# VectorE clips one of nine distance tiles itself in the deformable loop of a four-layer convolution block

## The chip, the cores and the metric

The kernel runs on one core of one Trainium2 chip. The metric is the device time of one execution in microseconds (us), the median of several runs. Times below are us unless marked ns.

## The reference

The input is `x`, 8 images of 32 channels and 128 x 128 pixels. Four layers follow one another, each `x = x + layer(_gn(x))` with a group normalisation `_gn`: a spectral convolution (FFT, mixing of 32 x 32 modes, inverse FFT), a graph convolution, a deformable convolution and a 3 x 3 convolution. The change lies in the third, whose core is this:

```python
def dsc_axis(x, offset, weight, axis):
    ...
    if axis == 'x':
        ix = wb + off
        iy = jnp.broadcast_to(hb, off.shape)
    else:
        iy = hb + off
        ix = jnp.broadcast_to(wb, off.shape)
    s = grid_sample_zeros(x, ix, iy)
    return jnp.einsum('bchwk,ock->bohw', s, weight)
...
out_x = dsc_axis(x, offset_x, dscx_w, 'x')
out_y = dsc_axis(x, offset_y, dscy_w, 'y')
out = jnp.concatenate([out_standard, out_x, out_y], axis=1)
out = conv2d(out, fus_w, None, padding=0)
return jax.nn.relu(batchnorm(out, fus_bn_g, fus_bn_b))
```

For each of nine taps a line of the image is sampled at a shifted, fractional place, between its two neighbours. Along one line that is a product with a matrix of hats, `max(0, 1 - |distance|)`.

## The kernel before

The program is a row of stages (spectral, graph convolution, depth convolution, offsets, deformable, last convolution) with barriers between them. The change is in the stage `deformable` (L1311 on), which takes the time from about 1975 to 4386 us of the profiled span. It works through 8 images of 64 steps each: in the first half of an image (m = 0 to 31) the lines lie along one axis, in the second half (m = 32 to 63) along the other. Image 0, a loop over images 1 to 6 two at a time, and image 7 are written out step by step, and each engine has its own list; semaphores alone join the lists.

A step has nine taps in three groups i = 0, 1, 2 of three tiles each, every tile 128 x 512. Its work is done two steps ahead (`ahead(b, m, 2)`), so T, the buffer of hats, has two halves:

- PE, `spreads` (L1611): three matmuls spread the sampling places of a group over 128 partitions, giving signed distances. Two go to `ps_a` (for i = 1 to two banks of `ps_z`), the third to the single bank `ps_d`. The third waits for `d_read`, which says that VectorE has read the bank's last content.
- ScalarE, `distances` (L1486): absolute values of the first two tiles of a group, 1024 columns in one pass, to T.
- VectorE, `near` (L1515): absolute value of the third tile, 512 columns from `ps_d` to T, by clearing the sign bit. It raises `d_read`.
- POOL, `hats` (L1442): once both have written a group, it clips the three tiles, 1536 columns, to 0 to 1 in place in T and raises `hat_p`. A hat is 1 minus the clipped distance: the weights `Z` hold the minus, and `read_o` adds the sum of the line, `S`.
- PE, `make_z` (L1637): the image's line times the weights of all nine taps, to `ps_z`; ScalarE and VectorE (`read_z`, L1520) copy it to Zs.
- PE, `apply` (L1659): 12 matmuls per group multiply Zs with the clipped tiles into `ps_o`. It waits for `hat_p` of its group.

VectorE's list of a step is: `near` 0; in the first half of an image `keep` (L1537), the copy of a line that PE has transposed (`turn`, L1648); `near` 1; `read_o` (L1526 or L1530), the step's result; `near` 2; `read_z`. Then follows, in steps 10 to 17 of each half, `normalise` (L1544), an eighth of the next half's image from SBUF to SBUF; in steps 18 to 25 `line_sums` (L1549); and in every third step from m = 4 to 25 `stats` (L1559) of the image before. POOL has, beside the clips, `finish` (L1452), an addition of 512 columns in every third step from m = 2 to 23. PE's list of a step is `apply` 0, `spreads` 0, `apply` 1, `turn`, `spreads` 1, `apply` 2, `spreads` 2, `make_z`, where spreads and make_z belong to step m + 2.

Of the kernel before, what the change touches and what calls it, by code (L numbers as in the profile page):

```python
# [9 lines left out]
I32 = mybir.dt.int32  # L10
ALU = mybir.AluOpType
# [27 lines left out]
def alone(eng, passed):  # L39

    eng.sem_inc(passed, 1)  # L41
# [1269 lines left out]
def deformable(nc, sems, images, GS, up, off, line, wt, uy, u, st):  # L1311
# [9 lines left out]
    with Stage(nc, sems, "df") as s:  # L1321
        IX = s.sb("ix", [P, PX], BF16)
        X = [s.sb(f"x{a}", [P, PX // 4]) for a in range(2)]
        T = s.sb("t", [P, 2, K9, 512])
# [7 lines left out]
        ps_d, ps_o = s.ps("d", [P, 512]), s.ps("o", [P, 512])  # L1332
        passed, ones, lined = s.sem("passed"), s.sem("ones"), s.sem("lined")
        x_in, ix_in = [s.sem(f"x_in{a}") for a in range(2)], [s.sem(f"ix_in{c}") for c in range(NI)]
        xn, xr, s_full, s_read = (s.sem(n) for n in ("xn", "xr", "s_full", "s_read"))
        a_full, a_read, d_full, d_read, hat_p = (s.sem(n) for n in ("a_full", "a_read", "d_full", "d_read", "hat_p"))
        z_full, zd_read, za_read = s.sem("z_full"), s.sem("zd_read"), s.sem("za_read")
        applied, o_read, turned, kept = (s.sem(n) for n in ("applied", "o_read", "turned", "kept"))
        u_in, uy_out, uy_in, u_out = (s.sem(n) for n in ("u_in", "uy_out", "uy_in", "u_out"))
# [1 line left out]
        ST = 2 * LINES  # L1341
# [6 lines left out]
        def images_in_turn(eng, image):  # L1348
            image(0, 0, True)
            with eng.Fori(0, (B - 2) // 2) as i:  # L1350
                for k in (1, 2):
                    image(2 * i + k, k % 2, True)
            image(B - 1, (B - 1) % 2, False)

        def ahead(b, m, by):
            return (b, m + by) if m + by < ST else (b + 1, m + by - ST)

        with s.block() as block:
# [75 lines left out]
            @block.gpsimd  # L1434
            def _(g):
                def hats(b, m, i):
                    g.wait_ge(a_read, 3 * (ST * b + m) + i + 2)
                    alone(g, passed)
                    g.wait_ge(d_read, 3 * (ST * b + m) + i + 2)
                    alone(g, passed)  # L1440
                    t = T[:, m % 2, 3 * i:3 * i + 3].rearrange("p k n -> p (k n)")
                    g.tensor_scalar(t, t, 1.0, 0.0, ALU.min, ALU.max).then_inc(hat_p, 1)  # L1442

                def finish(b, par, c):
                    r = slice(SC * c * W, SC * (c + 1) * W)
                    if c == 0:
                        g.wait_ge(uy_in, 64 * (b + 1))
                        alone(g, passed)
                    g.wait_ge(o_read, ST * b + LINES + SC * (c + 1) + 1)
                    alone(g, passed)  # L1450
                    ur = U[:, par].rearrange("p j w -> p (j w)")[:, r]
                    g.tensor_tensor(ur, ur, YR[:, r], ALU.add).then_inc(summed, 1)  # L1452

                def image(b, par, more):
                    behind = not (isinstance(b, int) and b == 0)
                    for m in range(ST):
                        for i in range(3):
                            if more or m + 2 < ST:
                                hats(*ahead(b, m, 2), i)
                        c, t = divmod(m - 2, 3)  # L1460
                        if behind and t == 0 and 0 <= c < NCH:
                            finish(b - 1, 1 - par, c)
                        c, t = divmod(m - 46, 3)
                        if not more and t == 0 and 0 <= c:
                            finish(b, par, c)

                g.sem_inc(summed, NCH)
                g.memset(IX[:], 1.0).then_inc(ones, 1)
                for m in range(2):
                    for i in range(3):  # L1470
                        hats(0, m, i)
                images_in_turn(g, image)
                for c in range(6, NCH):
                    finish(B - 1, (B - 1) % 2, c)
# [32 lines left out]
            def _(v):  # L1507
# [4 lines left out]

                def near(b, m, i):
                    v.wait_ge(d_full, 3 * (ST * b + m) + i + 1)
                    v.tensor_scalar(T[:, m % 2, 3 * i + 2].bitcast(I32), ps_d[:].bitcast(I32), 0x7fffffff, None,  # L1515
                                    ALU.bitwise_and).then_inc(d_read, 1)

                def read_z(b, m):
                    v.wait_ge(z_full, ST * b + m + 1)
# [42 lines left out]
                def image(b, par, more):  # L1562
                    behind = not (isinstance(b, int) and b == 0)
                    for m in range(ST):
                        a, j = divmod(m, LINES)
                        nb, na = (b, 1) if a == 0 else (b + 1, 0)
                        if more or m + 2 < ST:
                            near(*ahead(b, m, 2), 0)
                        if j == TJ and (more or a == 0):
                            read_s(nb, na)  # L1570
                        if 1 <= m <= LINES:
                            keep(b, m - 1)
                        if more or m + 2 < ST:
                            near(*ahead(b, m, 2), 1)
                        read_o(b, par, m)
                        if more or m + 2 < ST:
                            near(*ahead(b, m, 2), 2)
                            read_z(*ahead(b, m, 2))
                        if more or a == 0:
                            if 10 <= j < 18:  # L1580
                                normalise(nb, na, j - 10)
                            if 18 <= j < 26:
                                line_sums(nb, na, j - 18)
                        c, t = divmod(m - 4, 3)
                        if behind and t == 0 and 0 <= c < NCH:
                            stats(b - 1, 1 - par, c)
                        c, t = divmod(m - 48, 3)
                        if not more and t == 0 and 0 <= c:
                            stats(b, par, c)
# [17 lines left out]
            def _(pe):  # L1607
# [42 lines left out]
                def apply(b, m, i):  # L1650
                    n = ST * b + m
                    if i == 0:
                        pe.wait_ge(zd_read, n + 2)
                        pe.wait_ge(za_read, n + 2)
                        pe.wait_ge(o_read, n + 1)
                    pe.wait_ge(hat_p, 3 * n + i + 1)
                    for x, k in enumerate((2 * i, 2 * i + 1, 6 + i)):
                        for q in range(4):
                            mm = pe.matmul(ps_o[32 * q:32 * q + 32, 0:P], Zs[:, m % 2, q, 32 * k:32 * k + 32], T[:, m % 2, 3 * i + x, P * q:P * q + P],  # L1659
                                           start=(k == 0), stop=(k == K9 - 1))  # L1660
                    if i == 2:
                        mm.then_inc(applied, 1)
# [218 lines left out]
```

## Time and profile before

| what | value |
|---|---|
| median of 3 runs | 4879.14 us (4876.85 to 4884.68) |
| the profiled execution: its time, its span | 4866.46 us, 4864.8 us |
| mean granted clock of PE | 0.872 |
| busy over the span: PE, VectorE, ScalarE, POOL | 78%, 56%, 53%, 52% |
| POOL's clips, 1536 of 1484 ns | 2223.2 us |
| VectorE's `near`, 1536 of 690 ns | 1060.5 us |
| VectorE's `normalise`, 128 of 1296 ns | 165.3 us |

The span runs from the first to the last instruction of the execution that was profiled. A busy time is the sum of an engine's instructions; an engine that is not busy waits for another or for a transfer. In the rows further down, a time in brackets behind `idle before` is how long the engine stood still ahead of that row, with what ended it. A timeline merges like instructions that follow one another into one row with their count.

### The profile page before, as it was taken

Reading aid. Unit: us, or ns where it says so; the run is one execution under the profiler, and the core shown is the slowest. Engines: PE = TensorE matmul, PEld = TensorE weight load, DVE = VectorE, ACT = ScalarE, POOL = GpSimd, SP = SyncE. Lnnn points to the kernel's source line nnn. Section 1 sums busy time; section 2 is a strip of 40 time slices with the busy share of each in tenths; the row PEclk is TensorE's granted clock in tenths of the full one; section 3 lists DMA queues with packets and bytes.
Section 4 is the critical chain, followed back from the end, with each engine's and each line's share of the span. In section 5 each row is a group of like instructions: output and inputs, shape, how many; then the busy total and the mean of one; then the engine's idle time right before and its main releaser. Section 6 shows DMA issues by size and latency. Waiting matters only on the chain. (4 is left out here: it accounts for less than half of the span.)

```text
span 4864.8 us, 152164 instructions
## 1 busy us (share of the span) xinstructions
PE 3814.9 (78%) x59170; PEld 2257.8 (46%) x59170; DVE 2705.0 (56%) x5200; ACT 2583.3 (53%) x2871; POOL 2505.7 (52%) x1852
## 2 busy tenths in 40 slices
PE   7765568237999754799999999999999999990288
PEld 6664445232334321455555555555555555550133
DVE  4304636342333343677877778777687767863411
ACT  5500124231222243688787888878788788881111
POOL 0001200010000033799999999999999999990000
PEclk9955669558999876899999999999999999995699
DMA  3356669998787564332112311123111231119877
GB/s 100 72 120 156 184 149 257 280 283 202 213 228 215 182 196 127 65 60 49 41 40 56 66 48 43 39 56 66 48 40 43 56 65 49 38 31 275 210 177 171
DMA packets 763907, 583.31 MB, mean 120 GB/s; under 512 B 37135, under 2 KB 696207, under 8 KB 754351
## 3 DMA queue, kind: packets, MB, share of 16 engines
q1 hardware_dynamic: 611334, 419.35, 35.5%
q10 hardware_dynamic: 141984, 121.83, 8.3%
q0 software_dynamic: 9984, 33.56, 2.1%
q8 instruction: 441, 7.23, 0.6%
q14 instruction: 164, 1.34, 0.1%
HBM read 371.67 MB, written 202.93 MB: 118 GB/s over the span
## 5 line engine op out<-in xcount | busy, mean ns | idle before, releaser
L1442 POOL TENSOR_SCALAR df_t<-df_t 128x1536 f32<-128x1536 f32 x1536 | 2223.2, 1484 | 140.0 <-ACT df_t L1486 115.7
L1659 PE MATMUL df_o<-df_t,df_zs 128*32 128x128 f32 x36864 | 1373.7, 283 | 66.1 <-issue 54.8
L1515 DVE TENSOR_SCALAR df_t<-df_d 128x512 int32<-128x512 int32 x1536 | 1060.5, 690 | 431.7 <-PE df_d L1611 415.4
L1486 ACT ACTIVATE df_t<-df_a 128x1024 f32<-128x1024 f32 x1024 | 1050.0, 1025 | 333.4 <-PE df_a L1611 291.1
L1659 PEld LDWEIGHTS df_o<-df_t,df_zs 128*32 128x32 f32 x36864 | 940.6, 111 | 532.7 <-issue 455.3
L1611 PE MATMUL df_d<-df_ix,net_sel 11*128 11x512 bf16 x1536 | 604.6, 394 | 57.2 <-DVE df_t L1515 46.1
L1486 ACT ACTIVATE df_t<-df_z 128x1024 f32<-128x1024 f32 x512 | 524.8, 1025 | 165.1 <-PE df_z L1611 146.5
L1490 ACT ACTIVATE df_zs<-df_z 128x864 f32<-128x864 f32 x512 | 453.6, 886 | 1.9 <-PE df_z L1637 1.8
L1637 PE MATMUL df_z<-net_Z,df_x 32*128 32x288 f32 x4096 | 409.4, 458 | 0.5
L1611 PE MATMUL df_a<-df_ix,net_sel 11*128 11x512 bf16 x2048 | 406.0, 393 | 0.6 <-DVE df_s L1554 0.5
L1093 POOL CAST of_parts<-of_t_o 128x512 bf16<-128x512 f32 x64 | 40.3, 630 | 647.7 <-ACT of_t_o L1063 647.7
L1520 DVE COPY df_zs<-df_z 128x288 f32<-128x288 f32 x512 | 233.6, 456 | 18.8 <-PE df_z L1637 6.4
L797 POOL DMA_DIRECT2D x_2t<-r_xt x32 | 28.2, 887 | 410.8 <-ACT r_xt L826 395.2
L1186 PE MATMUL lc_c<-lc_xn,net_L 128*64 128x512 f32 x768 | 181.8, 604 | 69.6 <-DVE lc_x L1163 44.9
L975 PE MATMUL dc_c<-dc_x,net_LX 128*64 128x512 f32 x768 | 188.8, 623 | 55.5 <-DVE dc_xt L949 55.5
L1637 PEld LDWEIGHTS df_z<-net_Z,df_x 32*128 32x128 f32 x4096 | 177.1, 188 | 82.2 <-ACT df_t L1486 71.3
L1077 PE MATMUL of_f<-of_hi,net_PW 128*128 128x512 f32 x256 | 129.1, 668 | 109.3 <-ACT of_hi L1058 109.3
L1611 PE MATMUL df_z<-df_ix,net_sel 11*128 11x512 bf16 x1024 | 202.2, 392 | 2.1 <-DVE df_s L1554 1.5
L954 DVE BATCH_NORM_STATS2 net_sty<-dc_o 128x512 f32 x64 | 44.4, 694 | 284.6 <-ACT dc_o L992 284.6
L461 ACT ACTIVATE iv_z<-iv_z 128x512 f32<-128x512 f32 x32 | 19.1, 597 | 339.3 <-PE iv_z L420 339.3
L1611 PEld LDWEIGHTS df_a<-df_ix,net_sel 11*128 11x128 bf16 x2048 | 96.4, 91 | 210.6 <-issue 180.7
L1544 DVE TENSOR_SCALAR df_x<-df_x,net_GS 128x512 f32<-128x512 f32 x128 | 165.3, 1296 | 51.6 <-DMA df_x<-x_2t 51.6
(212 smaller groups left out, 4641.7 us busy)
## 6 DMA issues: line engine op xcount, KB each, us to landing
r_x<-x SPq DMA_DIRECT2D x64, 512.0 KB, 14.3
x<-r_x ACTq DMA_DIRECT2D x64, 512.0 KB, 11.3
gc_x<-x SPq DMA_DIRECT2D x240, 128.0 KB, 4.4
dc_x<-x SPq DMA_DIRECT2D x240, 128.0 KB, 3.3
dc_xt<-x_2t SPq DMA_DIRECT2D x240, 128.0 KB, 4.6
lc_x<-x SPq DMA_DIRECT2D x112, 256.0 KB, 5.2
fw_x<-in_x SPq DMA_DIRECT2D x32, 512.0 KB, 6.7
iv_x<-in_x SPq DMA_DIRECT2D x64, 256.0 KB, 4.7
```

What stands on the lines that cost most here:

```text
L975: mm = pe.matmul(bank[64 * t:64 * t + 64, :], wt[w_][:, d, :], t_[:, k, t:R2:2, d:d + W], start=(d == 0), stop=(d == 2))
L1077: mm = pe.matmul(ps_f[c % 4][:], wt["PW"][:, m, :], HI[:, k, m, 512 * c:512 * c + 512], start=(m == 0), stop=(m == 1))
L1186: mm = pe.matmul(bank[64 * t:64 * t + 64, :], w, line, start=(d == 0), stop=(d == 3))
L1442: g.tensor_scalar(t, t, 1.0, 0.0, ALU.min, ALU.max).then_inc(hat_p, 1)
L1486: act.activation(T[:, m % 2, 3 * i:3 * i + 2], src, ACT.Abs).then_inc(a_read, 1)
L1490: act.activation(Zs[:, m % 2, 1:4, :], ps_z[:, 1:4, 0:32 * K9], ACT.Copy).then_inc(za_read, 1)
L1515: v.tensor_scalar(T[:, m % 2, 3 * i + 2].bitcast(I32), ps_d[:].bitcast(I32), 0x7fffffff, None, ALU.bitwise_and).then_inc(d_read, 1)
L1520: v.tensor_copy(Zs[:, m % 2, 0, :], ps_z[:, 0, 0:32 * K9]).then_inc(zd_read, 1)
L1544: v.tensor_scalar(xp, xp, GS[:, 0, bass.ds(b, 1)], GS[:, 1, bass.ds(b, 1)], ALU.subtract, ALU.mult).then_inc(xn, 1)
L1611: return pe.matmul(out, wt["sel"][r, slot, :], ixv[r, :, P * j:P * j + P], start=True, stop=True)
L1637: mm = pe.matmul(ps_z[:, q, 0:32 * K9], X[a][r, P * j:P * j + P], wt["Z"][r, a, :], start=True, stop=True)
L1659: mm = pe.matmul(ps_o[32 * q:32 * q + 32, 0:P], Zs[:, m % 2, q, 32 * k:32 * k + 32], T[:, m % 2, 3 * i + x, P * q:P * q + P], start=(k == ...
```

## The change

In group 2 of each step VectorE makes the absolute value in place in PSUM, waits for its own semaphore `d_abs`, and then clips from `ps_d` to T in a second pass, which raises `d_read`. POOL clips only two tiles (1024 columns) of group 2 and no longer waits for `d_read` there; PE's `apply` 2 waits for `d_read` beside `hat_p`.

```diff
@@ hats
-                    g.wait_ge(d_read, 3 * (ST * b + m) + i + 2)
-                    alone(g, passed)
-                    t = T[:, m % 2, 3 * i:3 * i + 3].rearrange("p k n -> p (k n)")
+                    if i < 2:
+                        g.wait_ge(d_read, 3 * (ST * b + m) + i + 2)
+                        alone(g, passed)
+                    t = T[:, m % 2, 3 * i:3 * i + (3 if i < 2 else 2)].rearrange("p k n -> p (k n)")
                     g.tensor_scalar(t, t, 1.0, 0.0, ALU.min, ALU.max).then_inc(hat_p, 1)
@@ near
                     v.wait_ge(d_full, 3 * (ST * b + m) + i + 1)
-                    v.tensor_scalar(T[:, m % 2, 3 * i + 2].bitcast(I32), ps_d[:].bitcast(I32), 0x7fffffff, None,
-                                    ALU.bitwise_and).then_inc(d_read, 1)
+                    if i == 2:
+                        v.tensor_scalar(ps_d[:].bitcast(I32), ps_d[:].bitcast(I32), 0x7fffffff, None,
+                                        ALU.bitwise_and).then_inc(d_abs, 1)
+                        v.wait_ge(d_abs, ST * b + m + 1)
+                        v.tensor_scalar(T[:, m % 2, 3 * i + 2], ps_d[:], 1.0, 0.0, ALU.min, ALU.max).then_inc(d_read, 1)
+                    else:
+                        v.tensor_scalar(T[:, m % 2, 3 * i + 2].bitcast(I32), ps_d[:].bitcast(I32), 0x7fffffff, None,
+                                        ALU.bitwise_and).then_inc(d_read, 1)
@@ apply
                     pe.wait_ge(hat_p, 3 * n + i + 1)
+                    if i == 2:
+                        pe.wait_ge(d_read, 3 * n + 4)
```

On VectorE a step of image 0 stood like this before, from `near` 0 (with `keep`) to the copy of z:

```order
L1515 TENSOR_SCALAR df_t<-df_d 128x512 [waits df_d_full]
L1537 COPY df_yb<-df_z 128x4x32 [waits df_turned]
L1515 TENSOR_SCALAR df_t<-df_d 128x512 [waits df_d_full]
L1526 TENSOR_SCALAR df_xo<-df_o,df_s 128x128 [waits df_applied]
L1515 TENSOR_SCALAR df_t<-df_d 128x512 [waits df_d_full]
L1520 COPY df_zs<-df_z 128x288 [waits df_z_full]
```

and now the same step reads:

```order
L1522 TENSOR_SCALAR df_t<-df_d 128x512 [waits df_d_full]
L1544 COPY df_yb<-df_z 128x4x32 [waits df_turned]
L1522 TENSOR_SCALAR df_t<-df_d 128x512 [waits df_d_full]
L1533 TENSOR_SCALAR df_xo<-df_o,df_s 128x128 [waits df_applied]
L1517 TENSOR_SCALAR df_d<-df_d 128x512 [waits df_d_full]
L1520 TENSOR_SCALAR df_t<-df_d 128x512 [waits df_d_abs]
L1527 COPY df_zs<-df_z 128x288 [waits df_z_full]
```

The third read of `df_d` is now two passes, and the copy of z stands one place further back. On PE, from `apply` 1 of a step to the spreads of group 2, it was before:

```order
L1659 MATMUL df_o<-df_t,df_zs 32x128 [waits df_hat_p]
L1659 MATMUL df_o<-df_t,df_zs 32x128 x11
L1611 MATMUL df_z<-df_ix,net_sel 128x512 [waits df_za_read]
L1611 MATMUL df_z<-df_ix,net_sel 128x512
L1611 MATMUL df_d<-df_ix,net_sel 128x512 [waits df_d_read]
L1659 MATMUL df_o<-df_t,df_zs 32x128 [waits df_hat_p]
```

and is now:

```order
L1668 MATMUL df_o<-df_t,df_zs 32x128 [waits df_hat_p]
L1668 MATMUL df_o<-df_t,df_zs 32x128 x11
L1618 MATMUL df_z<-df_ix,net_sel 128x512 [waits df_za_read]
L1618 MATMUL df_z<-df_ix,net_sel 128x512
L1618 MATMUL df_d<-df_ix,net_sel 128x512 [waits df_d_read]
L1668 MATMUL df_o<-df_t,df_zs 32x128 [waits df_d_read,df_hat_p]
```

Only the last row's wait is new; nothing changes its place on PE, and ScalarE's list stays as it was.

## Rows read from the trace of the kernel before

**Rows 1.** The page's busy shares of the span, us and instructions of each engine.

```profile
PE 3814.9 (78%) x59170; PEld 2257.8 (46%) x59170; DVE 2705.0 (56%) x5200; ACT 2583.3 (53%) x2871; POOL 2505.7 (52%) x1852
```

**Rows 2.** The page's groups: busy us, mean ns of one, idle before and its releaser.

```profile
L1442 POOL TENSOR_SCALAR df_t<-df_t 128x1536 f32<-128x1536 f32 x1536 | 2223.2, 1484 | 140.0 <-ACT df_t L1486 115.7
...
L1515 DVE TENSOR_SCALAR df_t<-df_d 128x512 int32<-128x512 int32 x1536 | 1060.5, 690 | 431.7 <-PE df_d L1611 415.4
...
L1544 DVE TENSOR_SCALAR df_x<-df_x,net_GS 128x512 f32<-128x512 f32 x128 | 165.3, 1296 | 51.6 <-DMA df_x<-x_2t 51.6
```

**Rows 3.** Waits of the stage, 1975 to 4386 us: us in total, times, longest.

```profile
POOL df_t L1442 <- ACT df_t L1486: 115.7, 80, 32.2
...
PEld df_o L1659 <- POOL df_t L1442: 67.3, 217, 4.0
```

**Rows 4.** Timeline of VectorE, a plain step of a second half: start, us.

```profile
3050.49 0.69 DVE L1515 TENSOR_SCALAR df_t<-df_d 128x512 int32<-128x512 int32 x1
3051.14 0.46 DVE L1520 COPY df_zs<-df_z 128x288 f32<-128x288 f32 x1
3052.26 0.69 DVE L1515 TENSOR_SCALAR df_t<-df_d 128x512 int32<-128x512 int32 x1 [0.67 <-PE df_d L1611]
...
3054.61 0.69 DVE L1515 TENSOR_SCALAR df_t<-df_d 128x512 int32<-128x512 int32 x1
```

**Rows 5.** Timeline of PE's weight loads in the same step: spreads to df_d.

```profile
3051.80 0.09 PEld L1611 LDWEIGHTS df_d<-df_ix,net_sel 11*128 11x128 bf16 x1
...
3053.01 0.09 PEld L1611 LDWEIGHTS df_d<-df_ix,net_sel 11*128 11x128 bf16 x1
```

**Rows 6.** Timeline of POOL in a first half: the addition, then six clips.

```profile
2926.39 1.29 POOL L1452 TENSOR_TENSOR df_u<-df_u,df_yr 128x512 f32<-128x512 f32 x1
2927.64 8.63 POOL L1442 TENSOR_SCALAR df_t<-df_t 128x1536 f32<-128x1536 f32 x6
```

**Rows 7.** Timeline of VectorE, two steps of a first half, line sum and statistics included.

```profile
3004.81 0.46 DVE L1520 COPY df_zs<-df_z 128x288 f32<-128x288 f32 x1
3005.19 0.68 DVE L1549 TENSOR_REDUCE df_r<-df_x 128x4 f32<-128x512 f32 x1
...
3006.38 0.68 DVE L1515 TENSOR_SCALAR df_t<-df_d 128x512 int32<-128x512 int32 x1
...
3008.71 0.69 DVE L1515 TENSOR_SCALAR df_t<-df_d 128x512 int32<-128x512 int32 x1
...
3010.59 0.69 DVE L1515 TENSOR_SCALAR df_t<-df_d 128x512 int32<-128x512 int32 x1 [0.67 <-PE df_d L1611]
...
3013.14 0.69 DVE L1515 TENSOR_SCALAR df_t<-df_d 128x512 int32<-128x512 int32 x1
```

**Rows 8.** Normalise: before the loop (min/median/max ns, then timeline), and inside it.

```profile
L1544 DVE TENSOR_SCALAR df_x<-df_x,net_GS x8: 536/537/546, 1967.1 to 1970.3; 128x512 f32<-128x512 f32 x8
...
1968.97 1.91 DVE L1544 TENSOR_SCALAR df_x<-df_x,net_GS 128x512 f32<-128x512 f32 x4
1970.91 1.28 DVE L1549 TENSOR_REDUCE df_r<-df_x 128x4 f32<-128x512 f32 x2
...
2931.69 4.86 DVE L1544 TENSOR_SCALAR df_x<-df_x,net_GS 128x512 f32<-128x512 f32 x1
```

**Rows 9.** VectorE's result reads in image 4: steps 10, 18, 26, 42, 50, 58.

```profile
3230.35 0.35 DVE L1526 TENSOR_SCALAR df_xo<-df_o,df_s 128x128 f32<-128x128 f32 x1
...
3273.75 0.35 DVE L1526 TENSOR_SCALAR df_xo<-df_o,df_s 128x128 f32<-128x128 f32 x1
...
3309.97 0.35 DVE L1526 TENSOR_SCALAR df_xo<-df_o,df_s 128x128 f32<-128x128 f32 x1
...
3387.93 0.35 DVE L1530 SCALAR_TENSOR_TENSOR df_u<-df_o,df_s,df_u 128x128 f32<-128x128 f32 x1
...
3424.15 0.35 DVE L1530 SCALAR_TENSOR_TENSOR df_u<-df_o,df_s,df_u 128x128 f32<-128x128 f32 x1
...
3456.93 0.35 DVE L1530 SCALAR_TENSOR_TENSOR df_u<-df_o,df_s,df_u 128x128 f32<-128x128 f32 x1
```

More of the change, by code:

```diff
@@ L1335, in deformable @@
         xn, xr, s_full, s_read = (s.sem(n) for n in ("xn", "xr", "s_full", "s_read"))
-        a_full, a_read, d_full, d_read, hat_p = (s.sem(n) for n in ("a_full", "a_read", "d_full", "d_read", "hat_p"))
+        a_full, a_read, d_full, d_read, d_abs, hat_p = (s.sem(n) for n in ("a_full", "a_read", "d_full", "d_read", "d_abs", "hat_p"))
         z_full, zd_read, za_read = s.sem("z_full"), s.sem("zd_read"), s.sem("za_read")
```

## The prediction

> **What bounds the kernel now.** I read the page's busy shares first, then its groups, then waits and timeline of the one stage the change touches. Busy shares mislead here: over the whole span PE leads with 78% [rows 1], but inside the deformable stage POOL is the busiest, with 1536 clipping passes of 2223.2 us in all [rows 2]. The stage has 512 steps (8 images of 64). So the question is whether a step waits for POOL. Two views say no. In the waits of the whole stage PE's applies waited for POOL's clips 67.3 us in 217 cases, and POOL itself waited 115.7 us for ScalarE [rows 3]; POOL has a lead of two steps and lives on it. And in the timeline six clips back to back take 8.63 us, so three take 4.31 [rows 6], while a plain step of an image's second half takes 3054.61 - 3050.49 = 4.12 us [rows 4]: for stretches the steps outrun POOL, which they could not do if they waited for it.
>
> What does bound a step is a ring between PE and VectorE and ScalarE, because the spreads go to single PSUM buffers. On the VectorE side, all three third tiles of a step go through one bank, `df_d`. The reader should see the ring in two views side by side. VectorE's read of group 2 starts at 3050.49 and lasts 0.69; the bank is free at 3051.18, but PE loads the next spread only at 3051.80 [rows 5] since it still has work of its own: this side has 0.62 us to spare. The read of group 0 starts 0.46 after that load (3052.26), ends at 2.95, PE loads group 1's spread at 3053.01, 0.06 later: from here on the ring is tight, and the read of group 2 starts 2.35 us after that of group 0 [rows 4]. So the whole question is what fits into 0.62 us.
>
> In the first half PE also turns a line and VectorE keeps it; the step is 3013.14 - 3008.71 = 4.43 us, and group 0's read comes 1.88 after group 2's [rows 7].
>
> A third thing matters: `normalise`, VectorE's only pass in the stage that reads and writes SBUF in this size. Before POOL's first clip one takes 0.54 [rows 8]; over the whole stage the mean is 1.296 [rows 2]. One started at 2931.69 and took 4.86 us, to 2936.55 [rows 8]; POOL's run of six clips ended at 2936.27 [rows 6]. So it gets through only when POOL pauses, and all that is behind it on VectorE waits.
>
> **The change, part by part.**
>
> POOL: 512 of 1536 clips fall from 1536 to 1024 columns. By columns 1.44 becomes 0.96, 0.48 x 512 = 246 us of POOL's time. On the path I count none of it, since the steps don't wait for it; what it may give is a pause for normalise (below).
>
> VectorE: the read of group 2 becomes two passes over PSUM with a wait for its own semaphore between. The first (absolute value, PSUM to PSUM) has no row of its kind. Bounds: 0.54, the normalise without POOL, the shortest 512-column pass of the stage [rows 8], and 1.38, two reads' worth, as if reading and writing the one bank took turns. I take 0.69, the pass it is derived from, which reads the same bank [rows 2]. The wait: the first line sum waits for the normalise just before it and starts 0.03 after that ended (1968.97 + 1.91 = 1970.88, 1970.91) [rows 8]. The second pass: 0.69, again a PSUM read to SBUF.
>
> The Trainium skill's page "VectorE: DVE Perf Modes" (The DRAIN you can't avoid) says that a semaphore after each operation costs nothing extra over one after the last. Here a row without such a wait starts 0.65 after the read before it, 0.04 before that one's end [rows 4], so the trace gives the wait 0.07; by the page the pair would be 0.07 shorter and the total some 30 us lower.
>
> So the bank is free at 0.69 + 0.03 + 0.69 = 1.41 after the start of group 2's read, not 0.69, and the added 0.72 is more than the 0.62 to spare. What is queued behind on VectorE: the second pass starts at 0.72, `read_z` 0.65 later at 1.37, and what follows it (normalise, line sum or statistics) 0.38 after that (3004.81 to 3005.19 [rows 7]), at 1.75. PE's added wait is for a read of two steps before, long done: nothing, and at most the 0.06 of a response.
>
> By kind of step, with group 0's read at time g after group 2's, and the next group 2 at g + 2.35:
> - plain, second half: PE loads at 1.41 + 0.06 = 1.47, g = 1.93, step 4.28: +0.16.
> - plain, first half: g = 1.93 in place of 1.88: +0.05. With statistics (a line sum and a statistics pass take 3006.38 - 3005.19 = 1.19 together [rows 7], 0.60 each) g = 2.35, step 4.70: +0.27.
> - line sum: g = 1.75 + 0.60 = 2.35, step 4.70; with statistics too, 5.30.
> - normalise: POOL is no longer behind, so its three clips of a step, 1.44 + 1.44 + 0.96 = 3.84, start when group 0's read ends. The next normalise is due 2.35 - 0.69 + 1.75 = 3.41 after that, waits 0.43, takes 0.97 with its own 0.54, and as reads start some 0.08 before the end of a pass, g = 1.75 + 0.89 = 2.64, step 4.99.
>
> Against an image of before [rows 9], whose marks cut it into runs of eight steps:
> - normalise, first half: 3273.75 - 3230.35 = 43.40. After: 8 x 4.99 + 3 x 0.60 for statistics = 41.7, and POOL's addition of the image before (1.29 [rows 6]) falls into three of these steps and may go ahead of normalise: half of 3.9, 43.7: +0.3.
> - line sums, first half: 36.22. After 5 x 4.70 + 3 x 5.30 = 39.4: +3.2.
> - normalise, second half: 36.22. After 8 x 4.99 = 39.9: +3.7.
> - line sums, second half: 32.78. After 8 x 4.70 = 37.6: +4.8.
> - plain: first half 12 x 0.05 + 2 x 0.27 = 1.1; second half 12 x 0.16 = 1.9 (four of 16 lie in a stall of PE's issue that the change leaves alone).
>
> Sum 15.0 an image, 120 for eight; the last image's second half has no normalise or line sums, so 8.5 less and 16 x 0.16 = 2.6 more: **+114 us**. ScalarE's passes and everything outside the stage stay. The profiled execution took 4866.46 us (span 4864.8), 12.7 below the median of the runs, 4879.14. 4866.5 + 114 = 4980.5 for an execution like it, 4993 beside the median; I forecast **4993**, the timed figure.
>
> Ends. If every normalise took 0.54, g = 1.75 + 0.46 = 2.21 and its step is 4.56: 16 x 0.43 + 2.0 = 8.9 less an image, about +47, 4926. If each waited for a whole clip of 1.44 (1.98), the step is 6.0 and it is 16 x 1.01 + 1.9 = 18 more, about +250, 5130. Each 0.1 us on the first PSUM pass is 0.1 on nearly every step, some 46 of 64: 37 us.
>
> **The rivals.**
> - *POOL bounds after all (faster).* Then each step gives back POOL's 0.48: 4879 - 246 = 4633. For it: POOL is the busiest engine of the stage [rows 2]. It decides only where POOL's lead is used up; 217 waits of 1536 [rows 3], and steps of 4.12 against POOL's 4.31, speak against it. 6%.
> - *Normalise's relief pays for all (no change or a little faster).* The Trainium skill's page "SBUF — State Buffer" (SBUF: two separate sides) calls the ports that GpSimd and VectorE share an exclusive lock held for the whole instruction; the 4.86 us row agrees. As rows: normalise 0.54, and the PSUM pass at its low bound, 0.15 shorter, takes 0.15 off 32 steps and all of the plain ones' 3.0 an image: 47 - 8 x 7.8 = about -15, 4864; the case runs from there to 4900. For it: every normalise above 0.54 waited. Against: line sums have no such relief and cost 8.0 an image alone. 12%.
> - *The first pass is slow in PSUM.* It reads and writes one bank; at the upper bound 1.38 the ring has 0.69 more on 46 steps, 32 us an image, 254 in all: about 5250; anything above 0.98 brings it over 5100. No row speaks for it. 12%.
> - The forecast's mechanism, the `df_d` ring and VectorE's queue lengthened, at 4900 to 5100: 70%.
>
> **How the numbers follow.** 4993 is the likeliest case. The range 4900 to 5100 holds it with most of the normalise bound, and leaves out what the three rivals carry. A measurement of this kernel tells some 0.2%, 10 us. Faster by more: 6% and half of the second rival, 0.11. Within: 0.05. Slower: 0.84.
>
> **What would show it.** Right: POOL's busy time in the stage lower by 200 us or more, with idle time waiting for VectorE and ScalarE; clips of 1024 columns near 0.96; two VectorE groups of 512 passes near 0.69; plain steps of the second half at 4.28, line-sum steps at 4.70; PE's idle time before `df_d` waiting for VectorE up from before; normalise's mean near 1.0, with no 4.8 us passes. Wrong: plain steps still 4.12 (a ring with more room than I read), or a first pass well off 0.69, or normalise still at 1.3.

## The result and the profile after

The changed kernel takes 4983.75 us, the median of 4 runs (4980.94 to 4984.68), beside 4881.91 (4876.85 to 4886.96, 4 runs) for the kernel before: ratio 1.0208 (95% interval 1.019 to 1.0225), **102 us slower**. The forecast was 4993 (114 above the 4879.14 that it started from) in a range of 4900 to 5100. The execution that was profiled took 4983.91, its span 4982.2.

The page's busy shares after:

```profile
PE 3914.4 (79%) x59170; PEld 2292.7 (46%) x59170; DVE 2980.2 (60%) x5712; ACT 2579.3 (52%) x2871; POOL 2287.6 (46%) x1852
```

Beside [rows 1] POOL is busy for 218 us less and VectorE for 275 us more, by 512 instructions. (Busy time counts the overlap of two passes once, so it can be less than count times mean.) The page's groups after, to be held against [rows 2]:

```profile
L1443 POOL TENSOR_SCALAR df_t<-df_t 128x1536 f32<-128x1536 f32 (+1 forms) x1536 | 2002.5, 1327 | 453.4 <-ACT df_t L1487 234.1
...
L1522 DVE TENSOR_SCALAR df_t<-df_d 128x512 int32<-128x512 int32 x1024 | 704.3, 688 | 249.5 <-PE df_d L1618 218.8
...
L1520 DVE TENSOR_SCALAR df_t<-df_d 128x512 f32<-128x512 f32 x512 | 353.8, 691 | 17.6
L1517 DVE TENSOR_SCALAR df_d<-df_d 128x512 int32<-128x512 int32 x512 | 358.3, 700 | 8.2 <-PE df_d L1618 4.5
```

L1517 and L1520 are the new pair: 700 and 691 ns, hardly more than the plain read's 688. POOL's idle time ahead of clips has grown from 140 to 453 us: it has been relieved, and waits. POOL's clips by form, and VectorE's `normalise`, from the groups by line:

```profile
L1443 POOL TENSOR_SCALAR df_t<-df_t 128x1536 f32<-128x1536 f32 x1024 | 1487.2, 1469 | 428.8 <-DVE df_t L1522 214.8 <-ACT df_t L1487 209.5 <-issue 2.3
L1443 POOL TENSOR_SCALAR df_t<-df_t 128x1024 f32<-128x1024 f32 x512 | 533.8, 1043 | 24.6 <-ACT df_t L1487 24.6
...
L1551 DVE TENSOR_SCALAR df_x<-df_x,net_GS 128x512 f32<-128x512 f32 x128 | 132.8, 1042 | 51.6 <-DMA df_x<-x_2t 51.6
```

The waits of the stage after (us in total, times, longest), beside [rows 3]:

```profile
POOL df_t L1443 <- ACT df_t L1487: 234.1, 246, 32.3
...
POOL df_t L1443 <- DVE df_t L1522: 214.8, 224, 8.7
PEld df_d L1618 <- DVE df_t L1522: 124.4, 201, 1.3
...
PEld df_o L1668 <- POOL df_t L1443: 53.3, 227, 0.8
...
PEld df_d L1618 <- DVE df_t L1520: 28.1, 126, 1.2
```

For the spreads to `df_d` the same view of the kernel before had one row:

```profile
PEld df_d L1611 <- DVE df_t L1515: 74.6, 100, 4.8
```

PE's applies wait for POOL no longer than before (53.3 after 67.3 us); the spreads to `df_d` wait for VectorE, 124.4 and 28.1 after 74.6. A plain step of a second half, VectorE's timeline (start, duration), to be held against [rows 4]:

```profile
3443.88 0.70 DVE L1517 TENSOR_SCALAR df_d<-df_d 128x512 int32<-128x512 int32 x1
3444.61 0.69 DVE L1520 TENSOR_SCALAR df_t<-df_d 128x512 f32<-128x512 f32 x1
3445.22 0.45 DVE L1527 COPY df_zs<-df_z 128x288 f32<-128x288 f32 x1
3445.78 0.69 DVE L1522 TENSOR_SCALAR df_t<-df_d 128x512 int32<-128x512 int32 x1
...
3448.13 0.70 DVE L1517 TENSOR_SCALAR df_d<-df_d 128x512 int32<-128x512 int32 x1
```

and PE's load for the next spread to `df_d`, beside [rows 5]:

```profile
3445.36 0.09 PEld L1618 LDWEIGHTS df_d<-df_ix,net_sel 11*128 11x128 bf16 x1
```

The second pass ends at 3445.30, PE loads 0.06 later, and the step is 3448.13 - 3443.88 = 4.25 instead of 4.12. The 0.62 us that this side of the ring had to spare are gone, and 0.13 more.

### The profile page after: what moved, and what is told of

The parts are those of the page before. It is cut to its first block and busy times, and to the rows that moved or that the text cites. A ratio compares the mean times of both kernels' runs of the same rounds, so it can differ in the third digit from the quotient of the medians.

```text
span 4982.2 us, 152676 instructions
## 1 busy us (share of the span) xinstructions
PE 3914.4 (79%) x59170; PEld 2292.7 (46%) x59170; DVE 2980.2 (60%) x5712; ACT 2579.3 (52%) x2871; POOL 2287.6 (46%) x1852
## 5 line engine op out<-in xcount | busy, mean ns | idle before, releaser
L1443 POOL TENSOR_SCALAR df_t<-df_t 128x1536 f32<-128x1536 f32 (+1 forms) x1536 | 2002.5, 1327 | 453.4 <-ACT df_t L1487 234.1
L1522 DVE TENSOR_SCALAR df_t<-df_d 128x512 int32<-128x512 int32 x1024 | 704.3, 688 | 249.5 <-PE df_d L1618 218.8
L1520 DVE TENSOR_SCALAR df_t<-df_d 128x512 f32<-128x512 f32 x512 | 353.8, 691 | 17.6
L1517 DVE TENSOR_SCALAR df_d<-df_d 128x512 int32<-128x512 int32 x512 | 358.3, 700 | 8.2 <-PE df_d L1618 4.5
L1186 PE MATMUL lc_c<-lc_xn,net_L 128*64 128x512 f32 x768 | 195.9, 645 | 73.0 <-DVE lc_x L1163 49.0
L1618 PEld LDWEIGHTS df_d<-df_ix,net_sel 11*128 11x128 bf16 x1536 | 139.5, 91 | 166.2 <-DVE df_t L1522 124.4
```

The lines of the kernel that those rows point to most:

```text
L1186: mm = pe.matmul(bank[64 * t:64 * t + 64, :], w, line, start=(d == 0), stop=(d == 3))
L1517: v.tensor_scalar(ps_d[:].bitcast(I32), ps_d[:].bitcast(I32), 0x7fffffff, None, ALU.bitwise_and).then_inc(d_abs, 1)
L1520: v.tensor_scalar(T[:, m % 2, 3 * i + 2], ps_d[:], 1.0, 0.0, ALU.min, ALU.max).then_inc(d_read, 1)
L1618: return pe.matmul(out, wt["sel"][r, slot, :], ixv[r, :, P * j:P * j + P], start=True, stop=True)
```

## The experiments

Times of a step are distances between VectorE's result reads (`read_o`, one a step). Summed over the eight images (us), by stretch, in the one profiled execution of each kernel; a column counts the distances that end at its steps, so the `normalise` behind result 10 counts in step 11, and the last image's second half has neither normalise nor line sums:

| kernel | steps 11 to 18 (normalise, first half) | 43 to 50 (normalise, second half) | 19 to 26 and 51 to 58 (line sums) | 32 to 34 | the rest | stage |
|---|---|---|---|---|---|---|
| before | 336 | 291 | 555 | 139 | 1074 | 2395 |
| changed | 342 | 315 | 603 | 129 | 1103 | 2491 |
| e1 | 295 | 268 | 550 | 117 | 1080 | 2311 |
| e2 | 412 | 319 | 605 | 125 | 1106 | 2567 |
| e4 | 304 | 271 | 572 | 119 | 1087 | 2352 |
| e6 | 323 | 289 | 603 | 124 | 1101 | 2440 |
| e9 | 336 | 272 | 567 | 119 | 1077 | 2371 |
| e12 | 319 | 272 | 567 | 122 | 1086 | 2365 |

The theory was that of the prediction: the pair of passes costs through the ring and VectorE's queue, and POOL's relief acts only through `normalise`. The rival: POOL's columns are themselves time on the path. Steps 32 to 34 begin an image's second half. In the kernel before PE's weight loads for `apply` stand still there for 37 us in which they wait for nothing that the profile shows (`issue`), and 10 us for POOL's clips. Such stalls shift between steps 32 and 38 from kernel to kernel, and why was not followed.

### e1: POOL's half alone

VectorE makes its single pass again; the third tile of group 2 stays unclipped.

```diff
-                    if i == 2:
-                        v.tensor_scalar(ps_d[:].bitcast(I32), ...).then_inc(d_abs, 1)
-                        v.wait_ge(d_abs, ST * b + m + 1)
-                        v.tensor_scalar(T[:, m % 2, 3 * i + 2], ps_d[:], 1.0, 0.0, ALU.min, ALU.max).then_inc(d_read, 1)
-                    else:
+                    v.tensor_scalar(T[:, m % 2, 3 * i + 2].bitcast(I32), ps_d[:].bitcast(I32), ...).then_inc(d_read, 1)
```

> POOL clips two tiles of group 2 and VectorE makes its single pass as before; the third tile's clip of group 2 is left out. Ring theory (a step waits for the df_d ring and VectorE's list, POOL's load matters only through normalise's waits): plain steps stay at 4.43 and 4.12 us, the 4.8 us normalise passes vanish, 4835 to 4870 us in all. Rival (POOL's clips bound the steps): all of POOL's 0.48 us a step comes back, about 4640 us.

Measured: 4796.23 us (4788.7 to 4802.83) beside 4883.93, ratio 0.9825 (0.9782 to 0.9867): 88 us faster. Plain steps stay at 4.43 and 4.12, so the rival falls. The gain is larger than the 12 to 47 us expected. In the table 41 + 23 us come from the normalise stretches, as the theory has it; the 22 of steps 32 to 34 do not, and the theory has no term for them. There the idle time ahead of `apply` falls from 37 to 30 us for `issue` and from 10 to 4 us for POOL's clips; the cause of the rest stays open. PE's added wait on `d_read` is still in this kernel, and no cost of it shows. The `normalise` row, by line (1296 ns before):

```profile
L1545 DVE TENSOR_SCALAR df_x<-df_x,net_GS 128x512 f32<-128x512 f32 x128 | 115.2, 905 | 52.2 <-DMA df_x<-x_2t 52.2
```

### e2: VectorE's half alone

```diff
-                    if i < 2:
-                        g.wait_ge(d_read, 3 * (ST * b + m) + i + 2)
-                    t = T[:, m % 2, 3 * i:3 * i + (3 if i < 2 else 2)]...
+                    g.wait_ge(d_read, 3 * (ST * b + m) + i + 2)
+                    t = T[:, m % 2, 3 * i:3 * i + 3]...
```

> VectorE makes both passes, POOL clips all three tiles as before. Ring theory: plain steps as in the changed kernel (4.25 us in the second half) or at POOL's 4.29 to 4.31 where its lead is used up, normalise starved again (first one of a half 3 to 5 us), 5030 to 5080 us. Rival 1 (POOL's relief gave nothing in the changed kernel): 4984 us. Rival 2 (VectorE's added busy time of some 283 us all adds): about 5160 us.

Measured: 5049.0 (5039.19 to 5094.11) beside 4883.93, ratio 1.0369 (1.0292 to 1.0446). Line sums and plain steps read as in the changed kernel (605 and 1106 beside 603 and 1103); the 70 us between the two are the first-half normalises. One of them, on VectorE:

```profile
3337.14 3.48 DVE L1550 TENSOR_SCALAR df_x<-df_x,net_GS 128x512 f32<-128x512 f32 x1
```

and POOL's clips beside it:

```profile
3334.58 5.76 POOL L1442 TENSOR_SCALAR df_t<-df_t 128x1536 f32<-128x1536 f32 x4
```

The pass ends at 3340.62, 0.28 behind the last of POOL's clips (3340.34). So the pair of passes without POOL's relief costs 165 us, and the relief takes some 65 of it back (76 by the stage in the table). Both rivals, 4984 and 5160, fall.

### e3: the pair in group 1

```diff
-                    if i == 2:
+                    if i == 1:
...
-                    if i < 2:
+                    if i != 1:
...
-                    if i == 2:
-                        pe.wait_ge(d_read, 3 * n + 4)
+                    if i == 1:
+                        pe.wait_ge(d_read, 3 * n + 3)
```

> The same pair of passes, and POOL's two-tile clip, in group 1 in place of group 2. Ring theory: the 0.62 us to spare lies behind group 2's read alone, so group 1 pays all of 0.72 us: plain steps about 4.84 us in the second half and 4.95 in the first, 5130 to 5200 us. Rival (the added time counts wherever it stands on VectorE): as the changed kernel, 4984 us.

Measured: 5201.27 (5196.57 to 5217.41) beside 4883.93, ratio 1.0657 (1.0612 to 1.0702). Plain steps go to 4.71 in second halves and 5.16 in first ones (4.84 and 4.95 expected), by 0.59 and 0.73, where the same passes in group 2 cost 0.13 and 0.06. The rival (4984) falls: the slack belongs to the place behind group 2, as [rows 4, 5] had it.

### e4: half of the second pass

The second pass clips 256 columns; the other 256 of that tile keep a constant.

```diff
-                        v.tensor_scalar(T[:, m % 2, 3 * i + 2], ps_d[:], 1.0, 0.0, ALU.min, ALU.max).then_inc(d_read, 1)
+                        v.tensor_scalar(T[:, m % 2, 3 * i + 2, 0:256], ps_d[:, 0:256], 1.0, 0.0, ALU.min, ALU.max).then_inc(d_read, 1)
```

> The second pass clips only 256 of 512 columns; the other 256 columns of that tile are left at a constant. Ring theory: the pair is lengthened by some 0.45 us in place of 0.72, less than the 0.62 to spare, so plain steps are back at 4.12 and 4.43 us, line-sum steps at 4.36 to 4.44, normalise steps about 4.7, some 4900 us. Rival (the loss goes in proportion to VectorE's added time): 4882 + 102 x 0.45/0.72, about 4945 us, with plain steps of the second half near 4.20.

Measured: 4839.21 (4825.62 to 4849.41) beside 4883.93, ratio 0.9913 (0.9877 to 0.9948). The second pass takes 424 ns:

```profile
L1521 DVE TENSOR_SCALAR df_t<-df_d 128x256 f32<-128x256 f32 x512 | 217.2, 424 | 17.6
L1552 DVE TENSOR_SCALAR df_x<-df_x,net_GS 128x512 f32<-128x512 f32 x128 | 86.4, 680 | 51.9 <-DMA df_x<-x_2t 51.9
```

and plain steps are back at 4.43 and 4.12: 0.27 less on VectorE is worth 0.13 in a plain step of a second half and no more, so the loss does not go in proportion to VectorE's time (4945 by that rival). The time was well under the 4900 expected, since `normalise` fell to 680 ns as well. POOL's load is that of the changed kernel, so it is not the load alone that makes `normalise` wait; that the two lists now meet at another moment is likely, and not shown.

### e5: the second pass in SBUF

```diff
+                    v.tensor_scalar(T[:, m % 2, 3 * i + 2].bitcast(I32), ps_d[:].bitcast(I32), ...).then_inc(d_read, 1)
                     if i == 2:
-                        v.tensor_scalar(ps_d[:].bitcast(I32), ps_d[:].bitcast(I32), ...).then_inc(d_abs, 1)
-                        v.wait_ge(d_abs, ST * b + m + 1)
-                        v.tensor_scalar(T[:, m % 2, 3 * i + 2], ps_d[:], 1.0, 0.0, ALU.min, ALU.max).then_inc(d_read, 1)
+                        v.wait_ge(d_read, 3 * (ST * b + m) + 4)
+                        v.tensor_scalar(T[:, m % 2, 8], T[:, m % 2, 8], 1.0, 0.0, ALU.min, ALU.max).then_inc(d_abs, 1)
```

> The first pass writes the absolute value to T in SBUF and frees df_d, the second clips it there in place; POOL has two tiles as in the changed kernel. Theory of ring and port: the ring is as before the change, but the second pass shares a port with POOL and waits for its pauses, 0.9 to 1.5 us in place of 0.54, so that VectorE's list grows by more than the changed kernel's; 4960 to 5080 us. Rival (the ring alone made the loss): plain steps back at 4.12 and 4.43 us, about 4890 us or less.

Measured: 5095.27 (5083.43 to 5097.37) beside 4894.81, ratio 1.0408 (1.0367 to 1.0449): above the range expected. The bank comes free after 0.69, but the clip reads and writes SBUF beside POOL:

```profile
L1520 DVE TENSOR_SCALAR df_t<-df_t 128x512 f32<-128x512 f32 x512 | 519.6, 1015 | 17.4
```

1015 ns, where such a pass alone takes 537 [rows 8] and the one from PSUM 691. Most plain steps of a first half stay at 4.43; those of a second half become 4.3 to 4.5, line-sum steps 4.92: VectorE's queue has taken over from the ring. So the rival (the ring alone) falls. Against the pair in PSUM the way over SBUF lost some 100 us (1.0408 beside 1.0208). The Trainium skill's page "VectorE: DVE Perf Modes" (Rules for kernel authors) leaves the choice between working from PSUM at its lower rate and copying to SBUF first if many operations follow. Here a single one followed, beside a busy POOL, and PSUM was the better place.

### e6 and e7: POOL yields to normalise

In steps 10 to 17 of each half POOL's clip of group 2 waits for the `normalise` of that step; e6 in the changed kernel, e7 in the one before.

```diff
+                                if i == 2 and 10 <= j < 18 and (more or a == 0):
+                                    g.wait_ge(xn, 16 * nb + 8 * na + j - 9)
                                 hats(*ahead(b, m, 2), i)
```

> The changed kernel, with POOL waiting in steps 10 to 17 of each half until that step's normalise is done before it clips group 2. Port theory: normalise falls from 1.0 to 0.54 us in the second half and its steps from 4.97 to about 4.56 us, the total by 35 to 50 us, to about 4940 us. Rival (normalise is long for another reason): normalise stays at 1.0 us, 4984 us.

Measured: 4941.47 (4926.26 to 4950.44) beside 4894.81, ratio 1.0106 (1.0067 to 1.0145), and:

```profile
L1556 DVE TENSOR_SCALAR df_x<-df_x,net_GS 128x512 f32<-128x512 f32 x128 | 86.8, 683 | 51.9 <-DMA df_x<-x_2t 51.9
```

In second halves `normalise` takes 0.57 and its steps 4.53 (4.56 expected), so the rival falls. With `normalise` near its bare length of 537 ns [rows 8] the changed kernel is still slower than before, by 47 us. That is the +47 of the prediction's low end, and what remains is the ring and the queue.

> The kernel before, with the same wait on POOL. Port theory: POOL is a step behind there, so its wait is mostly met already and changes little in the first half (4870 to 4885 us); where it is met late, normalise gets 0.54 us. Rival: the wait throttles POOL so that PE has to wait for clips, over 4900 us.

Measured: 4908.03 (4894.56 to 4921.94) beside 4894.81, ratio 1.0028 (1.0007 to 1.005). The gain that was expected did not come. The time lies over 4900, as the rival had it, but the rival's reason fails: PE's loads for `apply` waited for POOL 73.6 us, hardly more than the 67.3 of [rows 3]. VectorE, one normalise of a second half and the step behind it:

```profile
3403.16 1.83 DVE L1549 TENSOR_SCALAR df_x<-df_x,net_GS 128x512 f32<-128x512 f32 x1
3404.91 0.68 DVE L1520 TENSOR_SCALAR df_t<-df_d 128x512 int32<-128x512 int32 x1
```

and POOL:

```profile
3400.38 4.33 POOL L1442 TENSOR_SCALAR df_t<-df_t 128x1536 f32<-128x1536 f32 x3 [0.72 <-ACT df_t L1491]
3405.43 4.33 POOL L1442 TENSOR_SCALAR df_t<-df_t 128x1536 f32<-128x1536 f32 x3 [0.72 <-DVE df_x L1549]
```

The wait gathers POOL's clips into runs of three that end at 3404.71, and `normalise`, due at 3403.16, stands behind the whole rest of the run: 1.83, and ends at 3404.99, 0.28 behind it. In the kernel before, in the same image, it was

```profile
3403.15 1.24 DVE L1544 TENSOR_SCALAR df_x<-df_x,net_GS 128x512 f32<-128x512 f32 x1
```

while POOL ran on without a pause:

```profile
3389.26 17.89 POOL L1442 TENSOR_SCALAR df_t<-df_t 128x1536 f32<-128x1536 f32 x12
```

Steps become 5.05 instead of 4.46.

### e8: the pair only in some steps

The change was kept for the work of steps 2 to 10 and 34 to 42, those just ahead of normalise, and undone elsewhere (`chosen(m, i)` in place of `i == 2`).

```diff
+        SEL = [m for m in range(4, 13)] + [m for m in range(36, 45)]
+        chosen = lambda m, i: i == 2 and m in SEL
```

> VectorE clips the third tile of group 2 only in the work done in steps 2 to 10 and 34 to 42 of an image, just ahead of the normalise steps; elsewhere as before. Ring theory: 0.06 and 0.13 us a step paid in 18 plain steps (some 1.7 us an image), POOL reaches the normalise steps without arrears and the 4.8 us passes vanish (4 to 6 us an image): 4840 to 4870 us, faster than both. Rival (starvation comes from POOL's load during the normalise steps themselves): 4885 to 4895 us.

Measured: 4877.97 (4852.6 to 4887.52) beside 4894.81, ratio 0.9965 (0.9942 to 0.9987). That is 17 us, within what was expected, but not by the terms expected. The normalise stretches of first halves fall from 336 to 306, and the steps that carry the pair cost 51 more (321 to 344 and 289 to 317), where 17 steps at 0.06 to 0.13 an image would make some 13. Part of the 51 is only moved: steps 32 to 34 take 12 less (127), and single steps of up to 8.6 us stand ahead of normalise in the kernel before too, of up to 10 here. What puts them there wasn't followed further.

### e9 to e12: a share by columns

VectorE clips only the columns from 256 on (384 in e10) of that tile itself, with the rest's absolute value put between the two passes that depend on each other; POOL clips 1280 (1408) columns and waits for VectorE again.

```diff
-                    t = T[:, m % 2, 3 * i:3 * i + (3 if i < 2 else 2)].rearrange("p k n -> p (k n)")
+                    t = T[:, m % 2, 3 * i:3 * i + 3].rearrange("p k n -> p (k n)")
+                    if i == 2:
+                        t = t[:, 0:1024 + 256]
...
+                        v.tensor_scalar(ps_d[:, 256:512].bitcast(I32), ps_d[:, 256:512].bitcast(I32), ...).then_inc(d_abs, 1)
+                        v.tensor_scalar(T[:, m % 2, 3 * i + 2, 0:256].bitcast(I32), ps_d[:, 0:256].bitcast(I32), ...)
+                        v.wait_ge(d_abs, ST * b + m + 1)
+                        v.tensor_scalar(T[:, m % 2, 3 * i + 2, 256:512], ps_d[:, 256:512], 1.0, 0.0, ALU.min, ALU.max).then_inc(d_read, 1)
```

> The whole computation, the third tile of group 2 shared out by columns: VectorE takes the absolute value of columns 256 to 511 in place in PSUM, then that of columns 0 to 255 to T, then clips columns 256 to 511 to T; POOL clips 1280 columns of group 2 and again waits for VectorE. Three passes of 256 columns, 0.42 each by e4's short second pass, hold df_d for some 1.2 instead of 0.69. Ring theory: that stays inside the 0.62 to spare, so plain steps read 4.12 and 4.43 as before, line-sum steps 4.45, normalise steps 4.3 to 4.5, since POOL's three clips (1.44 + 1.44 + 1.2) still end before the step does: 4850 to 4890. Rival (the order of POOL behind VectorE counts, not the columns: with its wait for VectorE back, POOL starves normalise as in the kernel before): normalise at 1.2 or more and 4900 to 4940.

Measured: 4847.91 (4844.03 to 4851.92) beside 4876.98, ratio 0.9938 (0.9921 to 0.9954): **faster than both kernels**, with the whole computation, by 0.6% of the kernel before. A plain step on VectorE, and a `normalise` of the same half:

```profile
3364.78 0.43 DVE L1518 TENSOR_SCALAR df_d<-df_d 128x256 int32<-128x256 int32 x1
3365.12 0.41 DVE L1520 TENSOR_SCALAR df_t<-df_d 128x256 int32<-128x256 int32 x1
3365.45 0.41 DVE L1523 TENSOR_SCALAR df_t<-df_d 128x256 f32<-128x256 f32 x1
3365.78 0.45 DVE L1530 COPY df_zs<-df_z 128x288 f32<-128x288 f32 x1
3366.55 0.69 DVE L1525 TENSOR_SCALAR df_t<-df_d 128x512 int32<-128x512 int32 x1 [0.33 <-PE df_d L1621]
...
3378.74 0.63 DVE L1554 TENSOR_SCALAR df_x<-df_x,net_GS 128x512 f32<-128x512 f32 x1
```

The bank is held from 3364.78 to 3365.86, 1.08 against 1.42, inside the room of 0.69 + 0.62 = 1.31; the third pass starts 0.33 behind the second like any other, so its wait costs nothing. In second halves steps are 4.12, 4.29 with a line sum, 4.25 with normalise, where the rival expected POOL to starve it. In first halves that holds in part: the first normalise of the half still takes 2.6 to 3.0 in all images but the first, and that stretch stays at 336. The stage is 24 us shorter than before: 19 from the second halves' normalise and 20 from steps 32 to 34, which no term of the theory covers, less 12 for line sums and 3 for the rest.

> As e9, but VectorE clips only columns 384 to 511 itself and POOL 1408 columns of group 2. Passes of 0.55, 0.29 and 0.29 by columns hold df_d for 1.1. Ring theory: plain steps 4.12 and 4.43, line-sum steps 4.40; POOL has 0.12 less than before in a step of over 4.1, so normalise is relieved in the second half but perhaps not in the first steps of the first half: 4850 to 4890. Rival (every column that POOL sheds counts): normalise 1.0 or more, slower than e9 by 10 to 40.

Measured: 4852.7 (4847.76 to 4860.15) beside 4876.98, ratio 0.995 (0.9932 to 0.9967): not told apart from e9. Line sums cost less (558 beside 567), the second halves' normalises more (279 beside 272). `normalise` takes 1032 ns on average, as the rival had it (e9: 886), but the 10 to 40 us that it added to that did not come.

> e9 with the wait of e6: in steps 10 to 17 of each half POOL's clip of group 2 waits until normalise of that step is done. If normalise still stands behind POOL in e9, this gives it back as e6 did (42 on the changed kernel): normalise near 0.55 and 20 to 40 less than e9, below the kernel before by over 0.5%. If POOL needs the time itself (as in e7), its clips come late to PE's applies and the time is that of e9 or up to 30 above.

Measured: 4868.98 (4840.28 to 4878.9) beside 4876.98, ratio 0.9972 (0.9955 to 0.999). The wait of e6 takes 15 us off the first halves' normalise stretch (321) and puts 29 on the second halves' (301, by steps of 4.84 and normalises of 1.2): the effect of e7 again, so of its two cases the second came, in which POOL needs the time itself.

> e9 with the wait of e11 in the first halves of images only (steps 10 to 17). In e9 the normalises of second halves were at 0.63 already and those of first halves still began at 2.6 to 3.0; in e11 the eight steps behind the first-half waits took 320.9 in all images against 335.9 in e9, those behind the second-half waits 300.5 against 271.9. If these two add up, each half keeps its better version: e9's time less 15, 4825 to 4845, with first-half normalises of 0.5 to 1.5 and second-half ones at 0.63. Rival (the wait shifts POOL's clips into what follows): the gain comes back in the line-sum steps or in the next half, and the time is 4845 to 4870.

Measured: 4841.01 (4831.71 to 4858.55) beside 4872.56, ratio 0.9941 (0.992 to 0.9963). In the table the first halves keep the gain (319) and the second halves theirs (272), as expected, but 9 us come back in the rest and 3 in steps 32 to 34, and against e9's 0.9938 nothing is left that the timing can tell.

## Why the prediction was right

- **POOL off the path.** Right. It was relieved of 221 us of clips, and e1 shows that no plain step noticed. The start of a second half is an exception that the prediction didn't see: two of PE's waits of [rows 3], 4.0 and 3.9 us, stand in step 33.
- **The ring's room.** Right, by 0.01 to 0.03: second pass 0.73 after the first (forecast 0.72), PE's load at 1.48 (1.47), group 0's read at 1.90 (1.93), the plain second-half step 4.25 (4.28). First-half steps are 4.49 (4.48), with statistics 4.67 (4.70). First pass 0.70 (taken 0.69, bounds 0.54 and 1.38): the rival of the slow PSUM pass falls.
- **VectorE's queue.** Right. Line-sum steps take 4.63 (4.70), with statistics 5.22 (5.30). One of a second half:

```profile
3519.84 0.70 DVE L1517 TENSOR_SCALAR df_d<-df_d 128x512 int32<-128x512 int32 x1
...
3521.55 0.67 DVE L1556 TENSOR_REDUCE df_r<-df_x 128x4 f32<-128x512 f32 x1
3522.14 0.68 DVE L1522 TENSOR_SCALAR df_t<-df_d 128x512 int32<-128x512 int32 x1
...
3524.47 0.70 DVE L1517 TENSOR_SCALAR df_d<-df_d 128x512 int32<-128x512 int32 x1
```

Group 0's read follows the line sum at once, 2.30 after group 2's (2.35): up to there VectorE waits for nothing.

- **Normalise.** Right in kind, and close in size. A normalise step of the second half, VectorE:

```profile
3461.90 0.70 DVE L1517 TENSOR_SCALAR df_d<-df_d 128x512 int32<-128x512 int32 x1
3462.63 0.69 DVE L1520 TENSOR_SCALAR df_t<-df_d 128x512 f32<-128x512 f32 x1
3463.24 0.45 DVE L1527 COPY df_zs<-df_z 128x288 f32<-128x288 f32 x1
3463.61 1.02 DVE L1551 TENSOR_SCALAR df_x<-df_x,net_GS 128x512 f32<-128x512 f32 x1
3464.55 0.68 DVE L1522 TENSOR_SCALAR df_t<-df_d 128x512 int32<-128x512 int32 x1
...
3466.87 0.70 DVE L1517 TENSOR_SCALAR df_d<-df_d 128x512 int32<-128x512 int32 x1
```

and POOL:

```profile
3460.44 3.90 POOL L1443 TENSOR_SCALAR df_t<-df_t 128x1536 f32<-128x1536 f32 x3 [1.07 <-DVE df_t L1522]
3465.41 3.90 POOL L1443 TENSOR_SCALAR df_t<-df_t 128x1536 f32<-128x1536 f32 x3 [1.07 <-DVE df_t L1522]
```

POOL starts when group 0's read is done and clips for 3.90 (forecast 3.84); `normalise` is due at 3463.61, waits for the end of the run at 3464.34, and takes 1.02 (0.97). The step is 4.97 (4.99). No `normalise` of the stage takes more than 1.33, where the longest took 5.28 before. The prediction's reading of the 4.86 us row, that `normalise` gets through only when POOL pauses, is too strong: in e7's section a pass of 1.24 ended while POOL ran on. For the changed kernel this made no difference, because POOL does pause once a step there.
- **The sum.** The marks of image 4 that answer to [rows 9] (steps 10, 18, 26, 42, 50 and 58):

```profile
3295.24 0.35 DVE L1533 TENSOR_SCALAR df_xo<-df_o,df_s 128x128 f32<-128x128 f32 x1
3338.47 0.35 DVE L1533 TENSOR_SCALAR df_xo<-df_o,df_s 128x128 f32<-128x128 f32 x1
3377.28 0.35 DVE L1533 TENSOR_SCALAR df_xo<-df_o,df_s 128x128 f32<-128x128 f32 x1
3456.27 0.35 DVE L1537 SCALAR_TENSOR_TENSOR df_u<-df_o,df_s,df_u 128x128 f32<-128x128 f32 x1
3496.35 0.35 DVE L1537 SCALAR_TENSOR_TENSOR df_u<-df_o,df_s,df_u 128x128 f32<-128x128 f32 x1
3533.38 0.35 DVE L1537 SCALAR_TENSOR_TENSOR df_u<-df_o,df_s,df_u 128x128 f32<-128x128 f32 x1
```

They give 43.23, 38.81, 40.08 and 37.03, against 43.7, 39.4, 39.9 and 37.6. Over the stage the change cost 96 us, not 114. Two terms make the difference: line sums cost 48 us in place of 60, and steps 32 to 34, which the sum took as unchanged, became 10 us shorter; 4 us came back in the rest. The normalise terms came close: 5 us in first halves (2 forecast) and 24 in second ones (27). The profiled executions differ by 117.5, because 9 us more lie ahead of the stage and 13 behind it, where both kernels are alike; the medians differ by 102. That the forecast lies within 10 us of the median is in part luck: the stage came out 18 under its sum, and 22 us of the difference between the profiled executions have nothing to do with the change.
- **The rival that normalise's relief pays for all.** It fell, but the relief is larger than the prediction's rows could show: some 64 us in e1's normalise stretches, some 65 of 165 beside e2. In e4 and e9, where the pair fits into the room, the kernel is faster than before.

The trace puts 0.73 between the starts of the two passes, and 0.61 where no such wait stands between (3444.61 to 3445.22): the wait on its own semaphore costs VectorE 0.12 a step, and the prediction had read 0.07. The Trainium skill's page "VectorE: DVE Perf Modes" (The DRAIN you can't avoid) has a semaphore after each of eight copies cost nothing extra; for a pass that waits for the one just ahead of it the trace doesn't agree. e9 shows the wait free where another pass lies between.

## What to carry to other kernels

An engine with the most work in a stage need not be on its path: relieving POOL was worth something mainly where VectorE's one SBUF pass stood behind it. Before lengthening a pass, measure how long its buffer may be held; here 0.62 us were to be had and 0.73 were taken. Half the columns, in passes of 0.4 us that took 0.39 of the room, turned a loss of 2% into a gain of 0.6%. Where two passes depend on each other, put an independent one between them.

## What the runs showed of the hardware that was not expected

- A 128x512 VectorE pass that reads and writes one PSUM bank takes 700 ns, and 691 from PSUM to SBUF.
- Beside POOL's clips a VectorE pass from SBUF to SBUF can be dearer than one from PSUM: 1015 ns on average in e5 against 691, though it takes 537 alone.
- How long such a pass waits for POOL is a matter of moments. In e9 `normalise` took 0.63 while POOL ran twelve clips without a pause:

```profile
3365.14 16.77 POOL L1444 TENSOR_SCALAR df_t<-df_t 128x1536 f32<-128x1536 f32 x12
```

In [rows 8] it took 4.86: it started in the third of the six clips of [rows 6], passed the ends of three that another followed, and ended 0.28 behind the last. The Trainium skill's page "SBUF — State Buffer" (SBUF: two separate sides) has the pair of ports locked for a whole instruction by whichever starts first; that agrees with a wait to the end of one clip, and doesn't tell why one pass slips in at the next end and another misses three. No run here settles it.
- A clip of 1024 columns takes 1043 ns and one of 1536 takes 1469, so a third of the columns saves 0.43 and not 0.48 us.
